# Linear attention in one block, with separate banks for the second half and the negative absolute value on VectorE

**Profiler page.** One profiled execution on the slowest core, in us unless ns is written; L12 is line 12 of the kernel. 1 busy time (PEld: TensorE's weight loads), 2 busy tenths in 40 slices (PEclk: granted clock), 3 DMA queues, 4 the chain that ended last, 5 costly groups with the idle time before them and its releaser, 6 DMA issues. The chain is left out here.

```text
span 658.1 us, 15972 instructions; the slowest of 8 cores (645.5 to 658.1 us)
## 1 busy us (share of the span) xinstructions
PE 478.7 (73%) x6394; PEld 348.1 (53%) x6394; DVE 406.8 (62%) x1051; ACT 292.5 (44%) x853; POOL 363.0 (55%) x407
## 2 busy tenths in 40 slices
PE   2635558898888989938970677988535699777895
PEld 1434135677555667824550566766412368554774
DVE  3034487966788877555438967742645865586633
ACT  0250146875658767302354445432001477254841
POOL 3602499976589997142335864000328794489621
PEclk9877588999999999968995589776655789896887
DMA  8900001110001101000000000000000021001100
GB/s 237 281 4 0 0 17 25 41 34 2 9 17 33 33 19 25 1 2 0 0 1 0 4 5 4 4 4 4 1 0 0 1 49 26 0 1 33 34 9 20
DMA packets 11114, 16.22 MB, mean 25 GB/s; under 512 B 2336, under 2 KB 6304, under 8 KB 10912
## 3 DMA queue, kind: packets, MB, share of 16 engines
q1 hardware_dynamic: 11040, 15.20, 8.7%
HBM read 8.57 MB, written 0.33 MB: 14 GB/s over the span
## 5 line engine op out<-in xcount | busy, mean ns | idle before, releaser
L618 PE MATMUL bank<-wqkv,hT 128*128 128x512 f32 x104 | 68.5, 794 | 22.5 <-DVE hT L310 15.8
L521 ACT ACTIVATE probs<-logits,neg_max 128x128 f32<-128x128 f32 x208 | 80.9, 394 | 6.9 <-DVE neg_max L324 6.8
L253 POOL TENSOR_TENSOR rot_c<-rot_c,rot_s 128x1024 f32<-128x1024 f32 x26 | 61.3, 2357 | 33.8 <-DVE rot_s L367 33.7
L248 POOL TENSOR_TENSOR rnorm<-ss,minus_half 128x16 f32<-128x16 f32 x26 | 76.3, 2934 | 1.3
L492 ACT ACTIVATE sq<-bank 128x1024 f32<-128x1024 f32 x26 | 26.5, 1021 | 95.1 <-PE bank L618 95.1
L230 POOL TENSOR_TENSOR probs<-probs,sums 128x512 f32<-128x512 f32 x52 | 53.8, 1041 | 16.5 <-DVE sums L336 16.5
L259 POOL TENSOR_TENSOR rot_c<-rot_c,rnorm 128x1024 f32<-128x1024 f32 x26 | 49.5, 1902 | 1.3
L618 PEld LDWEIGHTS bank<-wqkv,hT 128*128 128x128 f32 x104 | 23.4, 246 | 49.9 <-issue 30.0
L365 DVE TENSOR_TENSOR rot_c<-bank,rope 128x1024 f32<-128x1024 f32 x26 | 31.8, 1222 | 23.4 <-ACT sq L492 22.9
L709 PE MATMUL bank<-kT,qT 64*64 64x128 f32 x832 | 31.9, 296 | 15.6 <-ACT qT L506 11.1
L725 PE MATMUL bank<-hnT,w 128*128 128x256 f32 (+1 forms) x168 | 40.5, 382 | 3.4 <-DVE rot_s L367 3.3
(11 more groups left out here) (294 smaller groups left out, 1237.3 us busy)
## 6 DMA issues: line engine op xcount, KB each, us to landing
v<-v SPq DMA_DIRECT2D x48, 128.0 KB, 2.3
wqkv<-in_wqkv_dram SPq DMA_DIRECT2D x1, 1536.0 KB, 13.9
rope_raw<-in_rope_dram SPq DMA_DIRECT2D x1, 1024.0 KB, 8.9
w<-in_w_dram SPq DMA_DIRECT2D x1, 682.0 KB, 13.3
a_x<-in_x_own_dram SPq DMA_DIRECT2D x2, 256.0 KB, 4.0
x_res<-in_x_ring_dram SPq DMA_DIRECT2D x1, 512.0 KB, 8.7
wo<-in_wo_dram SPq DMA_DIRECT2D x1, 512.0 KB, 12.9
a_weights<-in_a_w_dram SPq DMA_DIRECT2D x1, 448.0 KB, 4.7
```

Source lines behind the costliest of these rows:

```text
L248: nc.gpsimd.tensor_tensor(f.rnorm[:, g % 4, :], f.ss[:, g % 4, :], mem.minus_half[:, 0:16], ALU.pow).then_inc(sem["rnorm_ready"], 1)
L253: nc.gpsimd.tensor_tensor(f.rot_c[:, g % 2], f.rot_c[:, g % 2], f.rot_s[:, g % 2], ALU.add).then_inc(sem["rot_summed"], 1)
L521: last = nc.scalar.activation(f.probs[:, g % 4, h, :], f.logits[:, g % 2, h, :], ACT.Exp, bias=f.neg_max[:, g % 4, h:h + 1], accum_out=f.s ...
L618: last = nc.tensor.matmul(mem.bank12[:, a * 512:(a + 1) * 512], f.hT[:, c0:c0 + P], mem.wqkv[:, s.layer(g), a * 512:(a + 1) * 512], start= ...
```

**Old kernel.**

| | before |
|---|---|
| median of 3 runs | 660.97 us (659.25 to 663.33) |
| the profiled execution's own time | 659.94 us |
| its span, slowest core (core 0) | 658.1 us (cores: 645.5 to 658.1) |
| TensorE matmul busy | 478.7 us (73%) |
| VectorE busy | 406.8 us (62%) |
| GpSimd busy | 363.0 us (55%) |
| ScalarE busy | 292.5 us (44%) |
| granted TensorE clock, core 0, mean | 0.836 |

**Task.**

```python
q = _heads(softplus(gelu(x @ q_w1.T + q_b1) @ q_w2.T + q_b2), bsz, ntok)
k = _heads(softplus(gelu(x @ k_w1.T + k_b1) @ k_w2.T + k_b2), bsz, ntok)
v = _heads(gelu(x @ v_w.T + v_b), bsz, ntok)
g = _heads(gelu(x @ g_w.T + g_b), bsz, ntok)
z = jnp.einsum('bhcn,bhc->bhn', q, k.sum(axis=-1)) * SCALE
z = 1.0 / (z + dim)
A = jnp.einsum('bhcn,bhcm->bhnm', q, k)
out = jnp.einsum('bhnm,bhdm->bhdn', A, v) * SCALE
out = (out + v) * z[:, :, None, :]
out = out.reshape(bsz, ntok, dim) * g.reshape(bsz, ntok, dim)
return out @ p_w.T + p_b
```

**Patch.** The two blocks become one. The second half gets banks of its own for queries, keys, values and gates, and the linears reuse the banks of their half's queries and keys. ScalarE does the gelus of queries and keys of both halves first, then those of values and gates. VectorE normalises both halves before it copies the transposes. ScalarE's Abs becomes a VectorE instruction, min(-l, l), and Exp loses its scale of -1. The heads' product goes to bank3. Rest and arithmetic are as they were.

```diff
+    def banks(i):
+        return ((mem.bank12[:, 0:512], mem.bank12[:, 512:1024], mem.bank3[:, :], mem.bank45[:, 0:512]),
+                (mem.bank67[:, 0:512], mem.bank67[:, 512:1024], mem.bank0[:, :], mem.bank45[:, 512:1024]))[i]
+    def linear_banks(i):
+        return (mem.bank12, mem.bank67)[i]
 # vector
-            run_steps(NG, 1, [(0, xT), (-1, normalise), (1, g_in)], ahead=1)
+            def minus_absolute(i):
+                flat = a.lin[:, i].rearrange("p a n c -> p (a n c)")
+                dve.wait_ge(sem["a_lin_ready"], i + 1)
+                nc.vector.scalar_tensor_tensor(out=a.log[:, i].rearrange("p a n c -> p (a n c)"), in0=flat, scalar=-1.0,
+                                               in1=flat, op0=ALU.mult, op1=ALU.min).then_inc(sem["a_abs"], 1)
+            normalise(0)
+            normalise(1)
+            for i in range(NG):
+                xT(i)
+            for i in range(NG):
+                g_in(i)
             for i in range(NG):
                 linear(i)
+                minus_absolute(i)
             for i in range(NG):
                 softplus(i)
 # scalar
-            def gelus(i):
-                act.wait_ge(sem["a_up_done"], i + 1)
-                nc.scalar.activation(a.hq[:, 0, i, :], mem.bank12[:, 0:512], ACT.Gelu, bias=a.bias_ch[:, 0:1])
-                nc.scalar.activation(a.hq[:, 1, i, :], mem.bank12[:, 512:1024], ACT.Gelu, bias=a.bias_ch[:, 1:2])
-                nc.scalar.activation(a.vT[:, i, :], mem.bank3[:, :], ACT.Gelu, bias=a.bias_ch[:, 2:3]) \
-                    .then_inc(sem["a_hidden_ready"], 1)
-                act.wait_ge(sem["a_g_in_ready"], i + 1)
-                nc.scalar.activation(a.g[:, i], a.g_in[:, i], ACT.Gelu).then_inc(sem["a_g_ready"], 1)
+            def hidden(i):
+                act.wait_ge(sem["a_up_done"], i + 1)
+                for q in range(2):
+                    last = nc.scalar.activation(a.hq[:, q, i, :], banks(i)[q], ACT.Gelu, bias=a.bias_ch[:, q:q + 1])
+                last.then_inc(sem["a_hidden_ready"], 1)
+            def values(i):
+                nc.scalar.activation(a.vT[:, i, :], banks(i)[2], ACT.Gelu, bias=a.bias_ch[:, 2:3]).then_inc(sem["a_v_ready"], 1)
+                act.wait_ge(sem["a_g_in_ready"], i + 1)
+                nc.scalar.activation(a.g[:, i], a.g_in[:, i], ACT.Gelu).then_inc(sem["a_g_ready"], 1)
             for i in range(NG):
-                act.wait_ge(sem["a_lin_ready"], i + 1)
-                nc.scalar.activation(a.log[:, i], a.lin[:, i], ACT.Abs).then_inc(sem["a_abs"], 1)
+                hidden(i)
+            for i in range(NG):
+                values(i)
+            for i in range(NG):
                 act.wait_ge(sem["a_abs"], i + 1)
-                nc.scalar.activation(a.log[:, i], a.log[:, i], ACT.Exp, scale=-1.0) \
-                    .then_inc(sem["a_exp"], 1)
+                nc.scalar.activation(a.log[:, i], a.log[:, i], ACT.Exp).then_inc(sem["a_exp"], 1)
 # tensor
-            run_steps(NG, 1, [(0, transposes), (1, products)])
-    with nc.Block() as block:
+            transposes(0)
+            transposes(1)
+            products(0)
+            products(1)
+            linears(0)
+            linears(1)
+            pe.wait_ge(sem["a_v_ready"], NG)
```

More of the change, by code:

```diff
@@ L800 @@
 A_SEMS = ("a_stats_done", "a_var", "a_eps", "a_rstd", "a_normed", "a_xT_done", "a_xT_ready", "a_up_done", "a_hidden_ready",
-          "a_g_in_ready", "a_g_ready", "a_lin_done", "a_lin_ready", "a_abs", "a_exp", "a_log_ready", "a_qk_ready",
+          "a_v_ready", "a_g_in_ready", "a_g_ready", "a_lin_done", "a_lin_ready", "a_abs", "a_exp", "a_log_ready", "a_qk_ready",
           "a_heads_done", "a_heads_ready", "a_z_sum", "a_z_den", "a_z_ready", "a_mix_sum", "a_mix_ready", "a_mixT_done",
@@ L838, in g_in, with linear @@
                 dve.wait_ge(sem["a_up_done"], i + 1)
-                nc.vector.tensor_tensor(a.g_in[:, i], mem.bank45[:, 0:512].rearrange("p (n c) -> p n c", c=P),
+                nc.vector.tensor_tensor(a.g_in[:, i], banks(i)[3].rearrange("p (n c) -> p n c", c=P),
                                         a.bias_row[:, 0].unsqueeze(1).to_broadcast([P, GROUP, P]),
                                         ALU.add).then_inc(sem["a_g_in_ready"], 1)
-            run_steps(NG, 1, [(0, xT), (-1, normalise), (1, g_in)], ahead=1)
+            def linear(i):
+                dve.wait_ge(sem["a_lin_done"], i + 1)
+                nc.vector.tensor_tensor(a.lin[:, i], linear_banks(i)[:, :].rearrange("p (a n c) -> p a n c", a=2, c=P),
+                                        a.bias_row[:, 1:3].unsqueeze(2).to_broadcast([P, 2, GROUP, P]),
+                                        ALU.add).then_inc(sem["a_lin_ready"], 1)
@@ new lines, in minus_absolute, with softplus @@
+            def minus_absolute(i):
[3 more added lines that the diff above has]
+                                               in1=flat, op0=ALU.mult, op1=ALU.min).then_inc(sem["a_abs"], 1)
+            def softplus(i):
+                dve.wait_ge(sem["a_log_ready"], i + 1)
+                nc.vector.scalar_tensor_tensor(
+                    out=a.qk[:, i].rearrange("p a n c -> p (a n c)"),
+                    in0=a.lin[:, i].rearrange("p a n c -> p (a n c)"), scalar=0.0,
+                    in1=a.log[:, i].rearrange("p a n c -> p (a n c)"),
+                    op0=ALU.max, op1=ALU.add).then_inc(sem["a_qk_ready"], 1)
@@ new lines, in gated @@
+            def gated(i):
+                dve.wait_ge(sem["a_o_done"], i + 1)
+                dve.wait_ge(sem["a_g_ready"], i + 1)
+                nc.vector.tensor_tensor(a.o[:, :, GROUP * i:GROUP * (i + 1), :].rearrange("p h j n -> p j h n"),
+                                        mem.bank45[:, i * 512:(i + 1) * 512].rearrange("p (j h n) -> p j h n", j=GROUP, n=DA),
+                                        a.g[:, i].rearrange("p j (h n) -> p j h n", n=DA),
+                                        ALU.mult).then_inc(sem["a_o_ready"], 1)
@@ new lines, in residual @@
+            def residual(n):
+                dve.wait_ge(sem["a_y_done"], n + 1)
+                dve.wait_ge(sem["a_bias_added"], 1)
+                nc.vector.tensor_tensor(mem.x[:, 4 * n:4 * n + 4, :], mem.x[:, 4 * n:4 * n + 4, :],
+                                        mem.bank67[:, n * 512:(n + 1) * 512].rearrange("p (t c) -> p t c", t=4),
+                                        ALU.add).then_inc(sem["a_y_added"], 1)
+            normalise(0)
+            normalise(1)
+            for i in range(NG):
+                xT(i)
@@ new lines, in _ @@
+            for i in range(NG):
+                g_in(i)
+            for i in range(NG):
+                linear(i)
+                minus_absolute(i)
+            for i in range(NG):
+                softplus(i)
+            dve.wait_ge(sem["a_heads_done"], NG)
+            nc.vector.tensor_tensor(a.heads[:, :], mem.bank3[:, 0:P], a.blocks[:, :], ALU.mult) \
+                .then_inc(sem["a_heads_ready"], 1)
+            dve.wait_ge(sem["a_heads_ready"], 1)
+            nc.vector.tensor_reduce(a.z[:, 0:1], a.heads[:, :], AX.X, ALU.add).then_inc(sem["a_z_sum"], 1)
@@ new lines, in _ @@
+            nc.vector.scalar_tensor_tensor(out=a.mix[:, :], in0=a.heads[:, :], scalar=SCALE_A,
+                                           in1=mem.ident[:, :], op0=ALU.mult,
+                                           op1=ALU.add).then_inc(sem["a_mix_sum"], 1)
+            dve.wait_ge(sem["a_z_sum"], 1)
+            nc.vector.tensor_scalar(a.z[:, 1:2], a.z[:, 0:1], SCALE_A, float(P), ALU.mult,
+                                    ALU.add).then_inc(sem["a_z_den"], 1)
+            dve.wait_ge(sem["a_z_den"], 1)
@@ new lines, in _ @@
+            nc.vector.reciprocal(a.z[:, 2:3], a.z[:, 1:2]).then_inc(sem["a_z_ready"], 1)
+            dve.wait_ge(sem["a_z_ready"], 1)
+            dve.wait_ge(sem["a_mix_sum"], 1)
+            nc.vector.tensor_scalar(a.mix[:, :], a.mix[:, :], a.z[:, 2:3], None,
+                                    ALU.mult).then_inc(sem["a_mix_ready"], 1)
+            dve.wait_ge(sem["a_mixT_done"], 1)
+            nc.vector.tensor_copy(a.mixT[:, :], mem.bank0[:, 0:P]).then_inc(sem["a_mixT_ready"], 1)
+            for i in range(NG):
+                gated(i)
@@ L845, in _ @@
+            for n in range(NG):
+                residual(n)
         @block.gpsimd
@@ L872, in _ @@
         def _(act):
-            def gelus(i):
+            def hidden(i):
                 act.wait_ge(sem["a_up_done"], i + 1)
-                nc.scalar.activation(a.hq[:, 0, i, :], mem.bank12[:, 0:512], ACT.Gelu, bias=a.bias_ch[:, 0:1])
-                nc.scalar.activation(a.hq[:, 1, i, :], mem.bank12[:, 512:1024], ACT.Gelu, bias=a.bias_ch[:, 1:2])
-                nc.scalar.activation(a.vT[:, i, :], mem.bank3[:, :], ACT.Gelu, bias=a.bias_ch[:, 2:3]) \
-                    .then_inc(sem["a_hidden_ready"], 1)
+                for q in range(2):
[3 more added lines that the diff above has]
```

(39 more changed lines are left out.)

**After the run.** The edit saved 1.4% of the run time.

| | before | after |
|---|---|---|
| median | 662.15 us (659.25 to 666.5, 4 runs) | 652.08 us (651.7 to 652.83, 4 runs) |
| ratio after/before | | 0.9864, 95% interval 0.9821 to 0.9907 |
| span of the profiled execution, slowest core (core 0) | 658.1 us | 650.5 us |
| mean granted TensorE clock, core 0 | 0.836 | 0.847 |

The kernel became faster by 1.4%. In a second measurement the same pair gave 650.97 us against 666.22 us, ratio 0.9764 (0.9723 to 0.9804). In both, the changed kernel lies close to 651 to 652 us; it is the kernel before that varies. Ratios leave out executions in which one die ran disturbed.

What follows compares the result with a forecast made beforehand. In the first 60 us no engine is full; a chain of hand-overs bounds the time. Ln at 32.4 instead of 40.81 us takes 8.4 us off (block's end good 3, banks 2, Abs 2): 652.2 us, 8 in 10 between 649.0 and 655.5.

Steps and rivals of the forecast that it cites:

- the forecast's own chain: Linear attention, core 0: first products end near 19.5 us, second 23.2, second linears 25.1 to 27.0, minus-absolutes to 30.0, Ln 32.4.
- The rival: Later phases, granted clock averaging 0.83, return the time as lower clock; VectorE's added work lengthens the chain: about 663 us.

**Why the prediction was right, and where it was wrong.**

Main cause. The linear attention ends 7.3 us earlier on the mean core (54.09 instead of 61.36 us) because the end of the first block is gone, together with the waits that it used to hide. Before, TensorE's second multiplication of queries and keys could not start until every engine had finished the block, SyncE with its last load included, at about 30.6 us; after, it starts at 22.4 us (means of eight cores). With all of the change but the block's end put back, the softplus started 7.0 us later than in the changed kernel, and just 0.3 us earlier than before. The one block by itself, in the old kernel, brought 2.8 us there; all other parts without it, 0.3 us; all together 7.3 us. Alone the parts add to 3.1 us; the other 4.2 exist only when both are there, as the banks can save a wait only if the saved time isn't spent at the block's end.

The measured time fell by more than that, 10.1 us between the medians, and the change is not shown to be the cause of the difference. In the profiled executions the slowest core, core 0, gained 7.6 us: 4.7 in the linear attention and 2.9 behind it, where the code is the same. Its last layers took 6.7 us less, at a mean granted clock of 0.86 instead of 0.79, and its recurrence 3.6 us more, with the clock at 0.74 instead of 0.75; why the recurrence was longer stays open.

Point by point:

- *The end of the block is held by more than the gelus, by SyncE's loads; on core 0 its removal gives a good 3 us, the idle time of 3.01 us ahead of the second multiplication.* The cause is right, the size on core 0 is not the block's alone. On six of the eight cores before, the second multiplication started 0.40 to 0.45 us after SyncE's last issue had ended; with the end put back in the changed kernel it did so on all eight, and TensorE stood idle for 8.26 us on core 0. But on core 0 of the kernel before the last gelu ended at 30.11 us and SyncE's last issue at 30.28, so the gelus alone would have held the block nearly as long. With the one block alone that core started the second multiplication at 30.59 us instead of 30.72, or 1.4 us earlier counted from the landing of its data. The 3 us need the new order of the gelus too.
- *Separate banks take away a wait of 2 us, and the second products run at the full clock.* The wait is right: no idle time. With one set of banks again, a wait of 2.14 us came back, but only 1.0 us showed at the end, since the long instruction of the next step then fell away. The clock came out as forecast, 2.74 us instead of 4.51 on core 0, yet only core 0 had this to gain: the other seven had 2.81 us before. What those seven gained from the clock lies in the second multiplication, which took 5.20 to 6.60 us behind the wait for the block's end and takes 3.74 now.
- *The minus-absolute on VectorE takes about 1.2 us, like the softplus, so that two Abs of ScalarE less this cost is a gain of about 2 us.* This step failed. The first one took 3.68 us on core 0, and one of the two took 2.75 to 5.51 us on the other cores of that execution. It has two inputs in SBUF and had to wait until the product of rotary tables running on GpSimd was over: in two executions of the changed kernel, 16 cores, the long one always ended 1.08 or 1.09 us after GpSimd's last product. The softplus, from which the duration was taken, ran at 41.90 us, when GpSimd had long been idle. With Abs back on ScalarE the linear attention ended 1.9 us earlier; with the rotary products moved away it ended 2.6 us earlier, and Ln started at 32.07 us. The gain of 2 us was mis-sized as well: the forecast's own chain has 0.9 us for it (9.2 us from the start of the second multiplication to Ln, instead of 10.1), and 0.9 is what it brought once GpSimd was out of the way (32.82 against 33.75 us at the softplus, mean of the cores). So the order of the chain and its other durations were right; the forecast left out who else was using the memory.
- *Ln at 32.4 us, 8.4 us off on core 0, of which 3 for the block's end, 2 for the banks, 2 for the Abs.* It came at 34.76, 6.0 us off: the missing 2.4 is the long instruction (3.68 less 1.22). The three parts named add to 7 of the 8.4; in the forecast's chain the second multiplication starts 7.5 us earlier, 3 by the block, 2 by the banks, and 2.5 by earlier first and faster second products. From Ln to the layer norm core 0 then took 20.8 us instead of 19.5, at a lower granted clock, so that 4.7 us were left there and 7.3 on the mean core.
- *Core 2 would gain some 10 us.* Its layer norm started 6.2 us earlier (55.62 instead of 61.78 us); its long instruction took 5.51 us, 4.3 more than the short one.
- *All behind it is unchanged and moves up.* Unchanged in its code, not in its time: core 0 took 2.9 us less behind the linear attention, the mean core 2.0 us more. That the forecast of 652.2 us lies so close to the measured 652.1 is luck in part (the chain's 8.4 us alone would have given 652.6): 2.4 us too much at the minus-absolute and 1.4 from Ln to the layer norm stand against 2.9 us that core 0 gained in later phases, which the chain doesn't hold, and against a median of before that moved from 660.97 to 662.15 us with one more run. The rival, that the later phases give the time back as a lower clock, did not come about in the changed kernel's first layers, but it did in three variants of it (Abs back on ScalarE, rotary products held back, block's end put back); in the last layers it was the kernel before that had the lower clock.

On the long instruction, the Trainium skill, page "SBUF — State Buffer", section "Who interferes with whom", says: "A DVE instruction with two SBUF inputs contends with a GpSimd instruction that reads SBUF". It calls the port pair that the two share an exclusive lock, and has the order of issue decide who waits. The trace agrees in both directions: VectorE's instruction ended 1.1 us after GpSimd's on core 0, and on core 4, where VectorE was first, it took 1.23 us and GpSimd's product 5.55 us instead of 4.6. The additions that read PSUM and one SBUF tensor kept their 1.2 us beside GpSimd, as the section also has it for instructions with at most one SBUF input.

**What to carry to other kernels.**

Look at what ends a block: an engine whose queue is still issuing loads for much later holds all others there, and as long as it does, no better order inside the block shows. A wait can cost more than its length: behind the wait for the block's end the same matmuls took 5.20 to 6.60 us on seven cores, and 3.74 without it. Take a duration from a row only together with what the other engines did at that time: an instruction of VectorE with two SBUF inputs costs what it costs alone only while GpSimd isn't reading SBUF. A step that moves work onto such an engine can be worth less than nothing, here about 2 us less, and an instruction that becomes long as others get faster hides their gain, so undo each part by itself before crediting it.

**What the runs showed of the hardware.**

The granted clock of the later phases has levels that the linear attention's time doesn't explain. Stretches of the kernel with Abs back on ScalarE, core 0; columns are the stretch, its length, busy times of TensorE, its weight loads, VectorE, ScalarE and GpSimd with counts, then the granted clock, DMA share and GB/s:

```profile
100.00:115.00 15.00, 13.50 (x138) 9.23 (x137) 12.71 (x21) 10.64 (x40) 13.99 (x9) 0.81 0.16 36
115.00:130.00 15.00, 14.15 (x180) 11.23 (x179) 9.70 (x20) 10.73 (x35) 14.92 (x13) 0.81 0.08 20
130.00:150.00 20.00, 19.43 (x201) 15.07 (x199) 15.54 (x37) 13.93 (x45) 12.71 (x13) 0.81 0.12 28
150.00:170.00 20.00, 18.08 (x143) 14.58 (x144) 11.15 (x29) 9.54 (x28) 8.41 (x9) 0.81 0.03 8
...
200.00:220.00 20.00, 18.28 (x198) 13.07 (x198) 16.88 (x33) 17.69 (x50) 19.76 (x13) 1.00 0.12 27
```

The same stretches of the changed kernel (second measurement), core 0:

```profile
100.00:115.00 15.00, 12.34 (x142) 8.51 (x141) 13.49 (x22) 11.24 (x42) 13.93 (x9) 1.00 0.14 33
115.00:130.00 15.00, 13.39 (x186) 10.23 (x185) 11.33 (x26) 11.63 (x37) 15.00 (x12) 1.00 0.10 22
130.00:150.00 20.00, 16.96 (x206) 13.65 (x205) 15.97 (x34) 15.21 (x48) 15.44 (x16) 1.00 0.12 28
150.00:170.00 20.00, 17.17 (x158) 13.52 (x157) 13.40 (x33) 10.11 (x27) 7.63 (x8) 1.00 0.04 8
...
200.00:220.00 20.00, 18.45 (x240) 14.20 (x238) 16.56 (x32) 15.76 (x46) 19.84 (x14) 1.00 0.12 29
```

In the one the clock is 0.81 in all stretches from 100 to 170 us, in the other it is 1.00, with the same program on all engines in this phase. The first layers take 233 us at the one level and 226 us at the other, on every core of every trace, with little in between. This is as large as the whole gain of the change. In the first layers of the profiled executions no core of the kernel before, of the changed kernel or of the one with one set of banks had it; all eight had it with Abs on ScalarE, the four of die 1 with late rotary products and with two blocks, and cores 2 and 3 alone with the one block by itself.

The kernel before had the level elsewhere: in its last layers, on cores 0 and 1, where these layers took 176.9 and 172.3 us; on its other cores and on all cores of the changed kernel they took 165.9 to 170.3. Stretches of the kernel before, core 0, then of the changed kernel, core 0:

```profile
600.00:620.00 20.00, 17.17 (x188) 12.53 (x190) 11.75 (x21) 11.97 (x43) 16.86 (x14) 0.77 0.12 28
620.00:640.00 20.00, 18.88 (x209) 16.18 (x208) 9.26 (x29) 11.48 (x31) 6.29 (x8) 0.81 0.09 21
...
600.00:620.00 20.00, 16.46 (x228) 12.76 (x226) 13.25 (x24) 13.17 (x46) 17.38 (x13) 0.96 0.18 41
620.00:640.00 20.00, 18.06 (x190) 15.20 (x190) 9.46 (x34) 10.86 (x31) 6.09 (x10) 1.00 0.04 9
```

So part of the time that the slowest core gained, 6.7 us in these layers, goes with this level and not with the linear attention. Whether the change has a part in it is not shown.

The Trainium skill, page "TensorE: Matmul & The Clock Gate", section "Seeing it yourself", describes a peak-current limiter that takes a whole die to 13/16 of the clock. The level in the rows, 0.81, agrees with it, and so do the three kernels in which whole dies had it; cores 2 and 3 at 0.81 with cores 0 and 1 of the same die at 1.00, and cores 0 and 1 of the kernel before at 0.81 from 620 to 640 us with cores 2 and 3 at 1.00, do not, and there the measurement decides.

That the same level is why the kernel before took 666 us on one chip and 657 us on another is likely, since on the one with 666 us most of its executions had cores with a mean clock of 0.82 and the longest spans; it was not seen in a trace of those executions. What decides whether a kernel gets the level stays open. It was not chance alone: with Abs on ScalarE the slowest core had a mean clock of 0.81 to 0.82 in all eight executions behind its ratio, and in none of the 16 of the kernel before, run in turn with it, did it lie below 0.84. The changed kernel was not run in turn with them. It was not the length of the linear attention alone either, since the kernel with two blocks, as long as the kernel before, had it. For a change worth 1%, the time alone would have misjudged three of the five variants; the start of the next phase, mean of the cores, told them apart.
